# Query and key projections between the gate/up products, fourteen early maxima, and a tail with five score banks and half projections

**Profiler page.** The page is one execution under the profiler, slowest core; times in us unless marked ns, Lnnn a source line. Parts: engine busy times, 40 slices in busy tenths (PEclk is TensorE's granted clock), DMA queues, the critical chain, the costliest instruction groups (busy, mean ns, idle before and its releaser), DMA issues.

```text
span 836.3 us, 17423 instructions
## 1 busy us (share of the span) xinstructions
PE 824.1 (99%) x7032; PEld 349.5 (42%) x7032; DVE 723.1 (86%) x888; ACT 630.9 (75%) x1156; POOL 103.9 (12%) x198
## 2 busy tenths in 40 slices
PE   8998999999999999999999999999999999999998
PEld 6664653333333333333333333333333333344766
DVE  4775689999999999999999999999999999945453
ACT  2342237999989899999998999998898999976231
POOL 4763240000000110000001100000010000003100
PEclk9997999999999999999999999999999999999999
DMA  5123423202121221202021302021322210011111
GB/s 153 61 62 109 155 102 127 67 19 63 31 51 44 78 62 49 62 20 65 16 80 44 81 15 67 22 60 32 78 59 63 53 29 15 16 30 42 40 38 38
DMA packets 29036, 47.95 MB, mean 57 GB/s; under 512 B 9612, under 2 KB 15756, under 8 KB 26908
## 3 DMA queue, kind: packets, MB, share of 16 engines
q1 hardware_dynamic: 28956, 46.84, 19.9%
HBM read 24.77 MB, written 21.76 MB: 56 GB/s over the span
## 4 chain that ended last, share of the span: by engine, by line
PE 88%; ACT 4%; DMA 3%; DVE 2%; SPq 1%; POOL 1%; issue 1%; DVEq 0%; POOLq 0%
PE ps_a L940 34%; PE ps_o L967 33%; PE ps_o L838 4%; PE ps_a L825 3%; PE ps_a L829 3%; PE ps_b L954 2%; ACT o_sb L560 2%; ACT probs L573 2%; PE ps_b L825 2%; PE ps_b L829 2%; PE ps_m L954 1%; PE ps_b L858 1%; PE ps_m L821 1%; DMA k_stack<-k_halves_scratch 1%; PE ps_a L1030 1%; DMA outputs_scratch<-o_sb 1%
## 5 line engine op out<-in xcount | busy, mean ns | idle before, releaser
L659 DVE TENSOR_REDUCE nmax<-ps_a 128x1 f32<-128x1024 f32 x512 | 612.0, 1220 | 19.1 <-PE ps_a L940 17.5
L573 ACT ACTIVATE probs<-ps_b 128x512 f32<-128x512 f32 x683 | 387.9, 597 | 44.9 <-PE ps_b L954 9.2
L940 PE MATMUL ps_a<-k_stack,q_stack 33*128 33x512 f32 x1024 | 364.8, 442 | 2.5 <-DMA k_stack<-k_halves_scratch 2.2
L967 PE MATMUL ps_o<-probs,v_all 128*9 128x256 f32 x4096 | 311.1, 381 | 0.0
L954 PE MATMUL ps_b<-q_stack,k_stack 35*128 35x512 f32 x683 | 275.9, 446 | 1.5
L940 PEld LDWEIGHTS ps_a<-k_stack,q_stack 33*128 33x128 f32 x1024 | 152.6, 185 | 214.3 <-DVE nmax L659 182.3
L573 ACT ACTIVATE probs<-ps_m 128x512 f32<-128x512 f32 x341 | 203.5, 597 | 21.1 <-PE ps_b L954 2.3
L954 PE MATMUL ps_m<-q_stack,k_stack 35*128 35x512 f32 x341 | 152.2, 446 | 0.7
L967 PEld LDWEIGHTS ps_o<-probs,v_all 128*9 128x9 f32 x4096 | 64.0, 88 | 177.5 <-ACT probs L573 88.6
L954 PEld LDWEIGHTS ps_b<-q_stack,k_stack 35*128 35x128 f32 x683 | 113.6, 184 | 14.9 <-ACT probs L573 11.7
L493 POOL CAST m_halves<-nmax 128x16 fp32r<-128x16 f32 x32 | 6.3, 198 | 528.7 <-DVE nmax L659 528.6
(11 more groups left out here) (69 smaller groups left out, 376.8 us busy)
## 6 DMA issues: line engine op xcount, KB each, us to landing
q_stack<-q_halves_scratch SPq DMA_DIRECT2D x64, 128.0 KB
k_stack<-k_halves_scratch SPq DMA_DIRECT2D x64, 128.0 KB
outputs_scratch<-o_sb SPq DMA_DIRECT2D x32, 256.0 KB, 2.1
k_halves_scratch<-parts SPq DMA_DIRECT2D x9, 512.0 KB, 4.4
q_halves_scratch<-parts SPq DMA_DIRECT2D x14, 256.0 KB, 2.5
gathered<-outputs_scratch SPq DMA_DIRECT2D x8, 256.0 KB, 3.4
gathered<-inverse_sums_scratch SPq DMA_DIRECT2D x8, 256.0 KB, 3.2
out<-x SPq DMA_DIRECT2D x7, 256.0 KB, 2.3
```

The source lines that it names most:

```text
L573: act.activation(probs[:, s % 2, h, :], score_banks[plan_score(u, s, k)[0]][:, :], ACT.Exp, scale=SCALE_QK).then_inc(exp_done, 1)
L659: dve.tensor_reduce(nmax[:, half, j, a, t:t + 1], (bank or ps_a[j])[:, :, :], AX.XY, ALU.max, negate=True).then_inc(max_done, 1)
L940: mm = pe.matmul((bank or ps_a[j])[:, kh, :], q_stack[rows, c, half, a, q0:q0 + P], k_stack[rows, c, a, kh * 512:(kh + 1) * 512], start=Tr ...
L967: mm = pe.matmul(ps_o[VW * h:VW * h + DH + 1, cols], v_all[:, g // BG * KT + s, g % BG * GH + h, :], probs[:, s % 2, h, cols], start=(s == ...
```

**Starting point.**

- time, median of 3 (lowest, highest): 835.49 us (831.97, 835.66)
- the profiled execution's time / its span: 838.13 us / 836.3 us
- busy PE, DVE, ACT, POOL: 99%, 86%, 75%, 12%
- mean granted TensorE clock: 0.994
- chain that ended last, by engine: PE 88%, ACT 4%, DMA 3%, DVE 2%
- first feed-forward stage: about 10 to 111 us
- attention's steps with maxima / without / second feed-forward stage: about 130 to 735 / 735 to 766 / 766 to 836 us

**Task.**

```python
def _L0_attn_ref(x, qkv_w, qkv_b, out_w, out_b):
    qkv = (jnp.einsum('bne,fe->bnf', x, qkv_w) + qkv_b).reshape(b, n, 3, HEADS, HEAD_DIM)
    q, k, v = (qkv[:, :, 0], qkv[:, :, 1], qkv[:, :, 2])
    scores = jnp.einsum('bnhd,bmhd->bhnm', q, k) / jnp.sqrt(jnp.float32(HEAD_DIM))
    attn = jax.nn.softmax(scores, axis=-1)
    out = jnp.einsum('bhnm,bmhd->bnhd', attn, v).reshape(b, n, EMBED)
    return jnp.einsum('bne,fe->bnf', out, out_w) + out_b
...
def _L0_ffn_ref(x, w_gate, w_up, w_down):
    gate = jnp.einsum('bsd,hd->bsh', x, wg)
    up = jnp.einsum('bsd,hd->bsh', x, wu)
    h = jax.nn.silu(gate) * up
    return jnp.einsum('bsh,dh->bsd', h, wd)
...
x = x + 0.5 * _L0_ffn_ref(_layernorm(x, axis=-1), ...)
x = x + _L0_attn_ref(_layernorm(x, axis=-1), ...)
x = x + 0.5 * _L0_ffn_ref(_layernorm(x, axis=-1), ...)
```

**Patch.** In each block from the third on, the query/key/value projections of block n-2 and their splits stand ahead of the third gate/up pair and not behind it; they use `ps_a[0]` (blocks 0 to 5) where they used `ps_b`, and the second and third pairs both use `ps_b`. Early maxima have five places in a block and not four: fourteen of them, and two fewer between the feed-forward stage and attention. In the steps without maxima (but the first) scores go round five banks and not three, all four score products of a step are issued ahead of a whole `pv`, and most projections are done in two halves in neighbouring steps. The transposed inputs of the second feed-forward stage's first two blocks go to `ps_a[0]`. The warm-up has 18 products, not 22.

```diff
-PROJ_STEPS = (0, 1, 3, 5, 7, 8)
+PROJ_STEPS = ((0, 1), (1, 2), (3, 3), (4, 5), (5, 6), (7, 8))
...
-WARM_UP = 22
+WARM_UP = 18
...
-EARLY_MAX = {(n, place): 4 * (n - FIRST_EARLY) + place for n in range(FIRST_EARLY, NBLK) for place in range(4)}
+PLACES = [(n, place) for n in range(FIRST_EARLY, NBLK) for place in range(5) if (n, place) != (FIRST_EARLY, 1)]
+EARLY_MAX = {place: i for i, place in enumerate(PLACES)}
...
 def gate_pair(n, c):
-    return (3 * n + c) % 2 if n < 2 else c % 2
+    return (3 * n + c) % 2 if n < 2 else min(c, 1)
...
-def plan_score(u, s, k):
-    i = GH * (STEPS * u + s) + k
-    return i % 3, i - 2
+def plan_scores():
+    plan, used = {}, [0] * 5
+    for u in range(2 * GROUPS):
+        for s in range(STEPS):
+            z = tail_step(u >= LAST - 1, u % 2, s)
+            for k in range(GH):
+                banks = range(5) if z is not None and z >= 1 else range(3)
+                bank = min(banks, key=lambda b: used[b])
+                plan[u, s, k] = bank, used[bank]
+                used[bank] = GH * (STEPS * u + s) + k + 1
+    return plan
...
+        def qk_pair(n):
+            return pairs[0] if n < NBLK - 2 else pairs[1]
+        score_banks = [ps_b[0][:, :], ps_b[1][:, :], ps_m[:, :], ps_a[1][:, 0, :], ps_a[1][:, 1, :]]
...
         def xT_bank(stage, n):
-            return ps_a[1][:, n, :] if stage == 3 and n < 2 else ps_m[:, :]
+            return ps_a[0][:, n, :] if stage == 3 and n < 2 else ps_m[:, :]
...
                 silu_chunk(n, 1, pairs[gate_pair(n, 1)][0])
+                if n >= 2:
+                    if n == 2:
+                        act.wait_ge(attn_w_loaded, 16 * 5)
+                    split_upper(n - 2)
+                    copy_v(n - 2)
                 if n < NBLK - 1:
                     copy_xT(1, n + 1)
                 silu_chunk(n, 2, pairs[gate_pair(n, 2)][0])
-                if n == 2:
-                    act.wait_ge(attn_w_loaded, 16 * 5)
-                if n >= 2:
-                    split_upper(n - 2)
-                    copy_v(n - 2)
...
+                early_max(n, 1)
                 if n >= 1:
                     second_stats(n - 1)
                 gated(n, n % 2, 1, pairs[gate_pair(n, 1)][1])
-                early_max(n, 1)
+                early_max(n, 2)
+                if n == 1:
+                    dve.wait_ge(attn_w_loaded, 16 * 5)
+                if n >= 2:
+                    split_lower(n - 2)
+                early_max(n, 3)
                 gated(n, n % 2, 2, pairs[gate_pair(n, 2)][1])
-                early_max(n, 2)
+                early_max(n, 4)
...
-                if n == 1:
-                    dve.wait_ge(attn_w_loaded, 16 * 5)
-                if n >= 2:
-                    split_lower(n - 2)
-                early_max(n, 3)
...
+                early_max(n, 1)
+                if n >= 1:
                     pe.wait_ge(silu_done, CH * n)
                     pe.wait_ge(hid_done, CH * n)
                 hidden(n, n, 1, pairs[gate_pair(n, 1)])
-                early_max(n, 1)
-                if n < NBLK - 1:
-                    transpose_xn(1, n + 1)
-                pe.wait_ge(silu_done, CH * n + 1)
-                pe.wait_ge(hid_done, CH * n + 1)
-                hidden(n, n, 2, pairs[gate_pair(n, 2)])
                 early_max(n, 2)
                 if n >= 2:
                     pe.wait_ge(xT_copied, T_INDEX[2, n - 2] + 1)
-                    pe.wait_ge(silu_done, CH * n + 2)
-                    pe.wait_ge(hid_done, CH * n + 2)
+                    pe.wait_ge(silu_done, CH * n + 1)
+                    pe.wait_ge(hid_done, CH * n + 1)
                     if n == 2:
                         pe.wait_ge(attn_w_loaded, 16 * 5)
                     project_qk(n - 2)
                     pe.wait_ge(res_done, n)
                     project_v(n - 2)
+                if n < NBLK - 1:
+                    transpose_xn(1, n + 1)
                 early_max(n, 3)
+                filled = CH * n + (2 if n >= 2 else 1)
+                pe.wait_ge(silu_done, filled)
+                pe.wait_ge(hid_done, filled)
+                hidden(n, n, 2, pairs[gate_pair(n, 2)])
+                early_max(n, 4)
...
-            lead_max(12)
+            lead_max(14)
...
-            for i in range(19, LEAD_TILES):
+            for i in range(20, LEAD_TILES):
                 fill(FILL)
                 lead_max(i)
...
                         for k, (j, kh) in enumerate(((0, 0), (0, 1), (1, 0), (1, 1))):
                             rows_max(j, kh)
                             scores_b(u, c, half, s, k)
-                            if k == 1:
+                            if k == 1 and (z is None or z == 0):
                                 pv_behind(u, g, c, s, 0)
-                        pv_behind(u, g, c, s, 1)
-                        if z in PROJ_STEPS:
-                            project(PROJ_STEPS.index(z))
+                        if z is None or z == 0:
+                            pv_behind(u, g, c, s, 1)
+                        else:
+                            pv_whole(u, s)
+                        for n, steps in enumerate(PROJ_STEPS):
+                            for part in range(2):
+                                if steps[part] == z:
+                                    project(n, part)
```

More of the change, by code:

```diff
@@ L97, in step_order @@
     return LONE_ORDER if u == LAST or u == LAST - 1 and s >= STEPS - LEAD else ORDER
-def plan_score(u, s, k):
-    i = GH * (STEPS * u + s) + k
-    return i % 3, i - 2
-def past(count):
-    return not isinstance(count, int) or count > 0
 def tail_step(last, half, s):
@@ L114, in tail_step, with past @@
     return z if last and z >= 0 else None
+def plan_scores():
[9 more added lines that the diff above has]
+    return plan
+def past(count):
+    return not isinstance(count, int) or count > 0
 def macaron(nc, x_in, wqkv_t, qk_b, v_b, wo_t, out_b, wg_t, wu_t, wd_t, out):
@@ L192, in macaron @@
         pairs = [(ps_a[0][:, 0, :], ps_a[0][:, 1, :]), (ps_b[0][:, :], ps_b[1][:, :])]
-        score_banks = [ps_b[0], ps_b[1], ps_m]
+        def qk_pair(n):
+            return pairs[0] if n < NBLK - 2 else pairs[1]
+        score_banks = [ps_b[0][:, :], ps_b[1][:, :], ps_m[:, :], ps_a[1][:, 0, :], ps_a[1][:, 1, :]]
+        scores = plan_scores()
         def proj_bank(n):
@@ L526, in split_upper @@
                     act.wait_ge(done, n + 1)
-                    act.activation(half_block(n, t, 0), pairs[1][t], ACT.Identity,
+                    act.activation(half_block(n, t, 0), qk_pair(n)[t], ACT.Identity,
                                    bias=b_qk[:, t:t + 1]).then_inc(upper_done, 1)
@@ L572, in unit @@
                             act.wait_ge(pv_done, g - 1)
-                        act.activation(probs[:, s % 2, h, :], score_banks[plan_score(u, s, k)[0]][:, :], ACT.Exp,
+                        act.activation(probs[:, s % 2, h, :], score_banks[scores[u, s, k][0]], ACT.Exp,
                                        scale=SCALE_QK).then_inc(exp_done, 1)
-                        if s == 0 and k == 1 and u > 0:
+                        if u > 0 and (s, k) == ((0, 3) if u == LAST else (0, 1)):
                             copy_o(u - 1)
@@ L649, in split_lower @@
                     dve.wait_ge(upper_done, 2 * n + t + 1)
-                    dve.scalar_tensor_tensor(half_block(n, t, 1), pairs[1][t], b_qk[:, t:t + 1],
+                    dve.scalar_tensor_tensor(half_block(n, t, 1), qk_pair(n)[t], b_qk[:, t:t + 1],
                                              half_block(n, t, 0).bitcast(F32), ALU.add,
@@ L723, in _ @@
                     turn_max(0, 0)
-                if i == 14:
+                if i == 16:
                     split_lower(NBLK - 2)
-                if i == 17:
+                if i == 18:
                     split_lower(NBLK - 1)
@@ L754, in project @@
                     dve.wait_ge(bias_added, NBLK)
-                if z - 1 in PROJ_STEPS:
-                    n = PROJ_STEPS.index(z - 1)
+                for n in [n for n, steps in enumerate(PROJ_STEPS) if steps[1] == z - 1]:
                     add_projected(n)
@@ L819, in transpose_xn @@
                     pe.wait_ge(xT_copied, i)
+                if stage == 3 and n < 2:
+                    pe.wait_ge(proj_added, NBLK - 3 + n)
                 for j in range(BT):
@@ L856, in project_qk @@
             def project_qk(n):
-                for t, (bank, done) in enumerate(((pairs[1][0], q_done), (pairs[1][1], k_done))):
+                for t, (bank, done) in enumerate(zip(qk_pair(n), (q_done, k_done))):
                     pe.matmul(bank, w_qkv[:, t * DIM:(t + 1) * DIM], xT2[:, n % 2, :],
@@ L885, in first_ffn @@
                 pe.wait_ge(xT_copied, T_INDEX[1, n] + 1)
-                if n > 0:
-                    pe.wait_ge(silu_done, CH * n if n > 2 else CH * n - 1)
-                    pe.wait_ge(hid_done, CH * n if n > 2 else CH * n - 1)
+                if n >= 3:
```

(53 more changed lines are left out.)

**After the run.** Change in run time: -0.38%.

| | before | changed |
|---|---|---|
| time, median of 16 executions | 832.08 us | 829.68 us |
| lowest | 831.32 us | 829.1 us |
| ratio to before, 95% interval | | 0.9962 [0.9951, 0.9974] |

The change makes the kernel 2.4 us faster by the medians, which is 0.3%; by the ratio it is 0.4%. The forecast was 8.2 us less than 835.49 us; over 16 executions the kernel before stands at 832.08 us.

A forecast was written before the change was run, and what follows sets the result against it. TensorE was taken to bound both changed stages, through its work, idle spells and clock. The terms summed as 835.5 - 6.9 + 1.7 - 1.5 - 1.2 - 0.3 = 827.3 us, range 823.3 to 831.8 us.

The forecast's parts named there:

- The wait for the first stacks and the clock behind it: First feed-forward stage, the main term: earlier split and load remove a 2.15 us TensorE wait and 4.7 us lost to half clock, -6.9 us.
- Two more maxima in the stage: First feed-forward stage: each costs TensorE 0.66 us and about 0.2 us in the product behind it, +1.7 us.
- One filler (a product of TensorE whose result nothing uses) and one maximum fewer before attention: Ahead of steady attention: one filler and one maximum fewer (0.84 + 0.66 us), -1.5 us.
- The last steps: Last attention steps: the projections' work stays, five banks save at most about 0.2 us in each of ten steps, -1.2 us.
- The shorter warm-up: Kernel start: four fewer warm-up products let the first transpositions begin earlier, -0.3 us.

**Why the prediction missed the size.**

The direction was right and the time, 829.7 us, lies in the range, but the gain was forecast at 8.2 us and is 2.4 us, and a gain of 0.4% falls into the class "within 0.5%", which was given a chance of 0.12. The main cause of the gain is the last eleven attention steps, and it was forecast as one of the small terms. From the first output projection to the second feed-forward stage they take 26.35 us where they took 30.08, 3.7 us less. With those steps alone put back as before, the changed kernel took 833.2 us, at 1.0013 [0.9997, 1.0028] of the kernel before: all the rest of the change gains nothing, and by the traces loses 1.6 us (first projection at 731.14 us, against 729.58 in the kernel before at full clock).

- **The wait for the first stacks and the clock behind it, forecast at -6.9 us: the step that failed.** The mechanism was right: the split of queries and keys ends 4.5 us earlier, the load lands before it is wanted, and the wait is gone. The size came from one trace, in which the load landed late, TensorE idled 2.15 us and the granted clock was 0.50 behind it for some 4.7 us of loss. That execution took 838.1 us; the median of 16 is 832.08, and 12 of them took 831.3 to 832.7. With nothing changed but the order of issue in the last steps, a kernel is the kernel before for its first 729 us. In the trace of that one, with the clock at 1.00, the store ahead of that load took 1.87 us and not 3.33, the load landed 1.4 us earlier, and TensorE waited 0.76 us. So the term was worth 0.8 us there and not 6.9. The base was too high by the same sort of loss: 832 us would have been right, and not 835.5.
- **Two more maxima in the stage, +1.7 us.** They cost 1.71 us, the difference between fourteen and twelve from the first maximum to the last down product. The new order of the projections by itself costs 0.85 us more, which the forecast did not have.
- **One filler (a product of TensorE whose result nothing uses) and one maximum fewer before attention, -1.5 us: a wait overlooked.** The stretch from the last down product to attention's first `pv` went from 22.40 to 23.02 us. The renumbering of the maxima put the transposition of the first maxima, which waits for GpSimd, ahead of VectorE's split of block 6, for which TensorE waits: VectorE idle for 2.86 us, TensorE for 1.91. With the two VectorE instructions in the other order the stretch is 20.93 us, 1.47 less than before, as forecast, and the kernel takes 827.3 us and not 829.4.
- **The last steps, -1.2 us: the largest mis-sized term beside the first.** The forecast counted the five banks alone, at most 0.2 us in each of ten steps. About that much goes with them (2.13 to 1.96 us a step, with the projections halved as well), but the order of issue gives 0.32 us more: four score products in a row and a whole `pv` are 0.66 + 0.98 = 1.64 us of TensorE, two pairs with `pv` halves between them 0.43 + 0.55 + 0.43 + 0.55. Ten steps save 4.9 us. Halved projections give back 0.6 (7.1 us for all six, 6.5 when whole), and at the end TensorE is idle for 0.57 us, waiting for ScalarE's exponentials. The two parts need each other: the order alone, on three banks, made the kernel slower (837.1 us, 1.0085 [1.0056, 1.0114]), since the fourth product then waits for an exponential of its own step (TensorE idle for 0.45 us in nine of ten steps); the five banks and half projections in the old order left 832.2 us. What the banks and the halves do apart from each other, no run shows.
- **The shorter warm-up, -0.3 us: no gain to be seen.** The first gate product starts at 9.75 us in the changed kernel and at 9.77 and 9.82 in two traces with the longer warm-up; among six traces with the shorter one it is 9.52 to 10.36. TensorE is through with the down product ahead of the first maximum at 63.84 us instead of 64.71, and all but 0.1 of that 0.9 us comes later than the first gate product, from the new order of blocks 2 to 4.

The sum with the measured sizes, against the kernel before at full clock (up to the last steps from the trace of that order-only kernel, behind them from the profiled one, whose clock was 1.00 there): arrival and wait -1.63, first stage +2.56, way to attention +0.62, attention up to the last steps +0.01, last steps -3.73, second stage +0.09 = -2.08 us; the medians differ by 2.3 to 2.4 us.

That the time came within 2.4 us of the forecast is in good part luck. The base was 3.4 us too high while the main term was about 6 us too large, and the last steps' surplus of 2.5 us stood against the overlooked wait (2.1) and the cost of the new order (0.9).

The score products use the two halves of the array's rows in turn (`head_rows`, 33 or 35 rows from 0 or from 64), and four of them are started in 0.66 us where the profile of the changed kernel has 444 ns as the mean of one; so they overlap. The Trainium skill, "TensorE: Matmul & The Clock Gate", section "Part 3: Packing small matmuls — row/col tiling", states that matmuls on different row groups run concurrently and that a weight load overlaps with products in flight only where the row group differs. The overlap of products agrees with this trace; the part on weight loads no run here takes apart. That a `pv`, which takes all 128 rows, breaks such a run each time it stands in between is how we read the 0.32 us, and was not measured apart from the order itself.

**What to carry to other kernels.**

A loss read from one trace must be weighed against the spread of the times: where the profiled execution is the slowest of all, take its rare waits and low clock as what sometimes happens, and size the term from an undisturbed one. When a list of work is renumbered, follow every wait of the in-order engine beside it; an instruction that waits for a third engine must not slip ahead of one that the bottleneck needs. Issuing small products in a row paid here only with banks enough that none of them waited for its own step's consumer.

**What the runs showed of the hardware.**

An idle spell of TensorE as short as 2.15 us was followed by half clock (0.50 from 70 to 76 us) in the profiled execution of the kernel before. The changed kernel has a wait of 1.91 us for block 6's split, at 116 to 118 us, and four traces of kernels that are alike up to there show what followed it. In two the granted clock stayed at 1.00. In one, of the changed kernel with the old order in its last steps, it was 0.50 from 120 to 122 us and 1.00 again from 124 us on. In the changed kernel's first profile it was 0.50 from about 119 us and stayed there, in attention, with TensorE busy all the time:

```profile
130.00:140.00 10.00, 10.00 (x44) 3.51 (x45) 6.30 (x6) 5.03 (x10) 0.00 (x0) 0.50 0.00 0
```

This is the busy time in one stretch of that execution: PE, PEld, DVE, ACT, POOL, granted clock, DMA share, GB/s. The page has the low clock for twelve of its forty slices, about 284 us (12 x 945.9 / 40), and the execution took 947.8 us. That the low clock began behind the new wait is read from the trace. That the wait set it off is not shown: none of 39 executions of the kernel before, which lacks the wait, had a mean granted clock under 0.996, but one of five with the wait mended had 0.923.
